# Transformer kernel: order of ScalarE's copies in the attention rounds, and place of the front statistics

**Profile.** One profiled execution on the slowest core, in us unless ns is written; L12 is line 12 of the kernel. 1 busy time (PEld: TensorE's weight loads), 2 busy tenths in 40 slices (PEclk: granted clock), 3 DMA queues, 4 the chain that ended last, 5 costly groups with the idle time before them and its releaser, 6 DMA issues. The chain is left out here.

```text
span 693.0 us, 15586 instructions
## 1 busy us (share of the span) xinstructions
PE 625.9 (90%) x5603; PEld 541.6 (78%) x5603; DVE 450.9 (65%) x1111; ACT 357.3 (52%) x1003; POOL 280.6 (40%) x276
## 2 busy tenths in 40 slices
PE   5868998999999999998889969999989999899995
PEld 5757797988889898986778846666658888788885
DVE  5569768577776767688737877787876633344431
ACT  2355655566575747665547634665552232345430
POOL 3065667344243424442420327434411277025562
PEclk8999999999999999999999989999997999999998
DMA  8310500000000000000005562433302011435221
GB/s 291 89 70 1 94 10 2 8 0 8 0 0 8 0 8 0 0 0 0 1 2 143 133 180 68 112 80 99 91 14 77 16 49 30 95 99 113 47 20 15
DMA packets 50585, 35.91 MB, mean 52 GB/s; under 512 B 4837, under 2 KB 45849, under 8 KB 50540
## 3 DMA queue, kind: packets, MB, share of 16 engines
q1 hardware_dynamic: 42812, 26.57, 13.9%
q0 software_dynamic: 7152, 7.51, 5.5%
q10 hardware_dynamic: 576, 1.25, 0.5%
HBM read 16.56 MB, written 6.38 MB: 33 GB/s over the span
## 5 line engine op out<-in xcount | busy, mean ns | idle before, releaser
L394 POOL TENSOR_TENSOR probs<-probs,rec 128x1024 f32<-128x1024 f32 x64 | 121.0, 1894 | 198.5 <-DVE rec L878 197.9
L480 ACT ACTIVATE probs<-psS,nmx 128x256 f32<-128x256 f32 x256 | 118.1, 482 | 67.2 <-DVE nmx L868 67.1
L2366 DVE TENSOR_TENSOR m_a<-m_s,m_psU 128x256 f32<-128x256 f32 (+1 forms) x96 | 42.4, 443 | 62.1 <-ACT m_s L2194 61.9
L868 DVE TENSOR_REDUCE nmx<-psS 128x4 f32<-128x1024 f32 x64 | 75.3, 1217 | 7.6 <-PE psS L636 7.4
L2194 ACT ACTIVATE m_s<-m_psG 128x256 f32<-128x256 f32 (+1 forms) x96 | 38.5, 402 | 76.3 <-PE m_psU L2061 76.2
L647 PE MATMUL psT<-ident,probs 128*128 128x128 f32 x512 | 69.1, 278 | 6.4 <-DVE probs L873 3.6
L636 PE MATMUL psS<-k,q 64*128 64x256 f32 x512 | 65.1, 394 | 4.0 <-ACT probs L480 4.0
L647 PEld LDWEIGHTS psT<-ident,probs 128*128 128x128 f32 x512 | 57.2, 143 | 11.2 <-issue 6.4
L490 ACT COPY probs<-psT 128x512 f32<-128x512 f32 x64 | 38.4, 600 | 53.2 <-PE psT L647 53.2
L2046 POOL DMA_INDIRECT out<-m_eo,m_token x24 | 37.0, 1542 | 52.0 <-ACT m_eo L2210 31.5
L636 PEld LDWEIGHTS psS<-k,q 64*128 64x128 f32 x512 | 47.3, 188 | 13.3 <-issue 4.2
(11 more groups left out here) (302 smaller groups left out, 1632.8 us busy)
## 6 DMA issues: line engine op xcount, KB each, us to landing
s_kc<-k1T SPq DMA_DIRECT2D x16, 256.0 KB
s_k_blocks<-k1T SPq DMA_DIRECT2D x64, 48.0 KB
s_q_blocks<-wq POOLq DMA_DIRECT2D x64, 48.0 KB, 2.1
s_k_blocks<-zeros SPq DMA_DIRECT2D x1, 2048.0 KB, 10.0
sgu_raw<-in_L_ffn_rg SPq DMA_DIRECT2D x8, 256.0 KB, 3.4
sgu_raw<-in_L_ffn_ru SPq DMA_DIRECT2D x8, 256.0 KB, 4.7
rd<-in_L_ffn_rd SPq DMA_DIRECT2D x8, 256.0 KB, 5.0
gathered<-zeros SPq DMA_DIRECT2D x1, 1572.0 KB, 10.1
```

Of the source, the lines that this page charges most:

```text
L394: pool.tensor_tensor(part, part, rec[:, unit % 2, :].rearrange("p (h k) -> p h k", k=1).to_broadcast([P, 4, 256]), ALU.mult).then_inc(prob ...
L480: last = act.activation(pr[:, slot, r, i, :], psS[:, unit, r, 256 * i:256 * i + 256], ACT.Exp, bias=nmx[:, unit, h:h + 1], accum_out=total ...
L868: dve.tensor_reduce(nmx[:, unit, :], psS[:, unit, :, :].rearrange("p r (i k) -> p (r i) k", i=2), AX_X, ALU.max, negate=True).then_inc(max ...
L2366: dve.tensor_tensor(dst, s[:, k % 2, 0:n], psU[:, k % 2, 0:n], ALU.mult).then_inc(a_ready, 1)
```

**Starting point.**

| what | value |
|---|---|
| median of 3 runs | 694.75 us (694.71 to 696.32) |
| time of the profiled execution | 694.75 us |
| its span | 693.0 us |
| granted TensorE clock, mean share of full | 0.967 |
| TensorE matmul busy | 625.9 us (90%) |
| VectorE busy | 450.9 us (65%) |
| ScalarE busy | 357.3 us (52%) |
| GpSimd busy | 280.6 us (40%) |
| exponentials on ScalarE, line 480, 256 of them | 118.1 us, 482 ns each |
| ScalarE copies, line 490, 64 of them | 38.4 us, 600 ns each |
| transposes, line 647, 512 of them | 69.1 us |
| row maxima on VectorE, line 868, 64 of them | 75.3 us, 1217 ns each |

**Computes.**

```
x = x + L0_xattn(layernorm(x), ctx)     # 16 heads of 64, 128 context keys + 128 memory keys
x = x + L0_ffn(layernorm(x))            # h = LN(x) * gamma + beta (inside L0_ffn), 128 -> 512 -> 128, silu
x = x + L1_xattn(layernorm(x), ctx)     # 16 heads of 8
x = x + L1_ffn(layernorm(x))            # shared expert + 8 routed experts, top 2

L0_xattn:  q, k, v = queries @ wq + bq, keys @ wk + bk, values @ wv + bv
           k, v get 128 memory rows more (mk, mv)
           attn = softmax(q k^T / sqrt(64)); out = (attn v) @ wo + bo
```

**Modification.** On ScalarE, in every round but the last, the first copy of turns 1 to 3 goes from between the two groups of exponentials to behind both. In the first round, the statistics are spread over turns 0 to 3 in another way. The statistics of batches 0 to 11 go from the last round but one (turns 1 to 3) to the last round (turns 0 and 1). The two front chunks are transposed, scaled and split in turn 2 (FRONT_AT) and no longer in turns 0 and 1, and the fills f0 and f1 stand next to each other in FILLS_LAST.

```diff
-FILLS_LAST = ["pv0", "v3", "f0", "wo", "pv1", "f1", "pv2", "pv3", "pv4", "wo'"]
+FILLS_LAST = ["pv0", "v3", "wo", "pv1", "pv2", "f0", "f1", "pv3", "pv4", "wo'"]
+FRONT_AT = 2
...
 # ScalarE, attention_round
                     if not (r.last and mm == 3):
-                        exps(quad + 2, (2 * mm + 2) % 4)
-                        if mm and not r.last:
-                            copy_pT(r, mm, 0, quad)
-                        exps(quad + 3, (2 * mm + 3) % 4)
+                        for b in range(2):
+                            exps(quad + 2 + b, (2 * mm + 2 + b) % 4)
                     if mm == 0 and not r.last:
                         hi_of_fill(r, "xt")
-                    if r.last and mm < 2:
-                        scale_front(r, mm)
-                    if mm == 0 or r.last:
-                        copy_pT(r, mm, 0, quad)
+                    copy_pT(r, mm, 0, quad)
+                    if r.last and mm == FRONT_AT:
+                        scale_front(r, 0)
                     copy_pT(r, mm, 1, quad + 1)
...
+                    if r.last and mm == FRONT_AT:
+                        scale_front(r, 1)
...
 # TensorE, attention_round
-                        else:
-                            transpose_front(r, 0)
...
-                    elif mm == 1:
-                        transpose_front(r, 1)
+                    elif mm == FRONT_AT:
+                        transpose_front(r, 0)
...
                         project_q_or_k(r, f"q{mm}")
+                    elif mm == FRONT_AT:
+                        transpose_front(r, 1)
...
 # VectorE, attention_round
+                    if r.last and mm == FRONT_AT:
+                        norms_front(r, 1)
                     if ahead:
                         invert_total(quad + 3, 1)
-                    if r.last and mm == 0:
-                        norms_front(r, 1)
...
-                    if r.last and mm < 2:
-                        lo_of_front(r, mm)
+                    if r.last and mm >= FRONT_AT:
+                        lo_of_front(r, mm - FRONT_AT)
                     if r.first:
                         if mm == 0:
                             dve.wait_ge(x_loaded[1], 48)
-                            rest.moments(4, B)
-                        elif mm == 1:
+                        if mm < 2:
+                            rest.moments(4 + 6 * mm, 10 + 6 * mm)
+                        elif mm == 2:
                             rest.aggregate()
                             rest.guess()
-                        elif mm == 2:
-                            for _ in range(3):
-                                rest.step()
+                            rest.step()
+                        else:
+                            rest.step()
+                            rest.step()
                             normalise(2)
-                    if r is LAST_BUT_ONE:
-                        if mm == 1:
-                            bank, n = r.fill("wo")
-                            dve.wait_ge(misc_done[bank], n + 1)
+                    if r.last:
+                        if mm == 0:
                             early.moments(0, EARLY)
-                        elif mm == 2:
+                        elif mm == 1:
                             early.aggregate()
                             early.guess()
-                        elif mm == 3:
-                            for _ in range(3):
-                                early.step()
+                            early.step()
+                            early.step()
+                            early.step()
                             norms_front(r, 0)
```

**After the run.** Change in run time: +0.63%.

| | before | after |
|---|---|---|
| median | 695.05 us (12 runs, 693.59 to 698.18) | 698.66 us (12 runs, 696.53 to 702.79) |
| span of the profiled execution | 693.0 us | 698.3 us |
| ratio to the kernel before | | 1.0063 [1.0042, 1.0085] |

The changed kernel is 0.63% slower, 0.0063 x 695 = 4.4 us; 707 us had been forecast. The profiled execution took 700.09 us, so its span lies somewhat above the median run.

What follows compares the result with a forecast made beforehand. The prediction took a loop through several engines, with TensorE nearly full, to set the attention rounds' time. It added 12.6 us for the later copy and 0 for the other moves to 694.75 us: about 707 us, range 697 to 716.

Steps and rivals of the forecast that it cites:

- The direction: Whole kernel: slower by over 0.3% with chance 0.77, within 0.3% 0.08, faster by over 0.3% 0.15.
- the same loss in each of three turns: Attention, turns 1 to 3 of 7 rounds: the later copy loses 0.6 us in each, 21 x 0.6 = 12.6 us.
- The size of one turn: One middle turn: TensorE stands some 0.9 us for the bank, about 0.3 us comes back, leaving 0.6 us.
- its return: Same turn: about 0.3 us comes back, as the second copy no longer waits for exponentials and follows its transposes at once.
- In the first round the same work is only spread: First attention round: statistics, root steps and normalisation only spread differently over its turns, counted 0, give or take 3.
- The last two rounds are about even: Last two attention rounds: last but one sheds perhaps 3.8 us, the last takes the work over; counted 0, give or take 3.
- The path to a faster time: Attention: slack (ScalarE idle 2.07 us before exponentials) absorbs the copy, last round but one saves 3.8 us; about 691 us, faster 0.15.

**Why the prediction had the direction right and the size wrong.**

- **The direction was right, and its main cause too.** The prediction said that moving ScalarE's copy of the transposed probabilities behind all eight exponentials makes TensorE wait for the second transpose bank. That is the main cause of the slower time: with this move alone in the kernel before, the kernel took 0.88% longer (6.1 us, interval 0.56 to 1.21%), more than the whole change costs (0.63%, 4.4 us). It holds beside the other parts too: the changes to the last two rounds alone measured 0.9954, and together with the copy's move (and the first round's moments spread over two turns) 1.0015, 4.2 us more.
- **The step that failed: the same loss in each of three turns.** The prediction priced one turn at 0.6 us (0.9 us of standing, 0.3 us returned) and took it 21 times, 12.6 us. The row that it read belonged to turn 3, where ScalarE had stood idle for 0.20 us before the copy. In turns 1 and 2 it had stood idle for 1.33 and 1.34 us, and the four exponentials that went ahead filled that time. With the copy moved in turns 1 and 2 only, the kernel measured 0.9986 [0.9965, 1.0007], so no loss; moved in turn 3 only, it measured 1.0121 [1.0085, 1.0157]. The chance for a loss was 7 turns and not 21.
- **The size of one turn was nearly right, and its return was misplaced.** In turn 3 TensorE waits 0.63 us for the copy, where 0.9 us had been forecast. The second four transposes start 1.26 us after the first, 0.8 us later than where they ran as one piece (some 0.4 us behind the first four). With the move in turn 3 only, each middle round grew by 0.8 us; the 0.3 us that was to come back there did not. The shorter round came in turns 1 and 2: 0.2 us a round where only those were moved.
- **"In the first round the same work is only spread", counted 0, was wrong.** With this part alone the kernel measured 1.0042 [1.0019, 1.0066], 2.9 us. The last root steps and the normalisation went to the end of round 0, right ahead of round 1's row maxima and of the copy that frees the projection bank. TensorE stood 4.28 us for it, and then ran at a granted clock of 0.68 for 6.9 us (3.52 us, then 0.64 for 7.4 us, in the changed kernel). The clock behind a stall is the term that was left out here: turn 0 of round 1 took 15.0 us in the changed kernel and not 13.0, which is all of what round 1 lost. With only these steps and the normalisation put back one turn earlier, the changed kernel measured 1.0015 and not 1.0063, and the stretch held the full clock.
- **"The last two rounds are about even", counted 0 give or take 3, was a gain at the edge of that.** With this part alone the kernel measured 0.9954 [0.9933, 0.9975], 3.2 us faster. The shed work was worth 5.0 us in the last round but one, more than the 3.8 us that the prediction named: 7.0 us of it stood in front of the row maxima of three turns, and the prediction named neither the aggregation nor the normalisation of the first front chunk, which stood there too. The last round paid 2.3 us for it in that run and 3.9 us in the changed kernel: in both its turn 1 went from 8.7 to 10.8 us.
- **That these two parts came to about nothing was luck.** Each was counted 0; together they measured +2.9 and -3.2 us, which cancel. Neither was right for a reason that the prediction gave.
- **The path to a faster time** that the prediction named, that slack takes in the later copy, was true of two turns in three. The idle time that decided stood ahead of the copy, and not ahead of the exponentials, where the prediction had read 2.07 us: that was in turn 3, the one turn that paid. Had turn 3 had the slack too, the parts as measured would sum to -1.0 + 2.9 - 3.2 = -1.3 us, an estimate that is smaller than the intervals, and not to the 691 us of that path.

The Trainium skill says in "TensorE: Matmul & The Clock Gate", section "What's actually happening", that a clock gate between the source and the array is set by how busy TensorE has been recently. The traces agree: the granted clock of the changed kernel was 0.75 in the stretch in which TensorE stood idle and 0.64 in the 7.4 us behind it, and it was 1.00 where the stall was taken away.

What stays open: the first row maximum of round 0 came at 39.8 us before and 40.9 after, though nothing ahead of it differs, and the other runs show 39.1 to 40.7; it is taken as scatter and wasn't followed up. The same holds for the stages behind the attention, 326.2 to 328.5 us over the eight kernels. With the copy moved alone, turn 3 of round 1 took 11.4 us at a granted clock of 0.72, against 9.4 to 10.0 us at 0.82 to 0.83 in three other kernels with the move there; what set the clock lower in that one execution isn't known.

**What to carry to other kernels.**

Before an instruction is moved behind others on its engine, read the idle time ahead of it in every turn of the loop, not in one: 1.3 us of idle time made the move free twice, and 0.20 us made it cost 0.8 us the third time. Small statistics go where no other engine's bank waits behind them; right ahead of a row maximum and a bank's copy they stop TensorE. A stall costs more than its length when the clock falls behind it: after 3.5 us of standing TensorE ran at 0.64 of its clock for 7.4 us. And a single stretch of one profiled execution can be off by 1 to 2 us through the clock alone, so compare it over several kernels that share it.

**What the runs showed that I had not expected.**

Tiny VectorE operations were held until a GpSimd operation ended. In the changed kernel the root step at 80.96 us took 1.92 us where its like takes 0.17, and ended at 82.88. GpSimd's timeline there:

```profile
79.00 1.89 POOL L395 TENSOR_TENSOR probs<-probs,rec 128x1024 f32<-128x1024 f32 x1
80.85 2.00 POOL L1206 TENSOR_SCALAR_AFFINE_SELECT select<-select 128x2048 bf16<-128x2048 bf16 x1
```

The second ends at 82.85. The step before it, at 80.44, took 0.48 us and ended at 80.92, as the first GpSimd operation did at 80.89. So the steps that were put into turn 3 took 2.4 us for their first two operations and not 0.34. They stand ahead of the copy that TensorE waited for, so about 2 us of its stall may come from here, an estimate from these rows; no run took it away alone. With the first round's part alone it was the same: the step from 80.12 us took 1.92 us and ended at 82.04, the GpSimd operation under way at 82.02. In the kernel before, where no such operation ran, all nine operations of the root steps took 0.16 or 0.17 us. The Trainium skill says in "SBUF — State Buffer", section "SBUF: two separate sides", that VectorE and GpSimd share a port pair as an exclusive lock, held for the whole instruction, and that a VectorE operation with two inputs in SBUF takes it against a GpSimd operation that reads SBUF. These rows agree: both root steps read two inputs from SBUF, and both GpSimd operations read it too.
